# Layer 2's cross attention in a four-layer decoder: the product of decayed scores and values with its operands exchanged

### What is the reference?

```python
ig = (x @ Wi + bi); fg = (x @ Wf + bf)            # gates, one for each head and row
log_D = log_fg + ig                                # from cumulative sums, lower triangle
D = exp(log_D - max_log_D)
qk = einsum('bhsd,bhtd->bhst', qh, kh) / sqrt(dh)
C = qk * D                                         # the decayed scores
normalizer = maximum(abs(C.sum(-1)), exp(-max_log_D))
h = einsum('bhst,bhtd->bhsd', C / (normalizer + EPS), vh)   # the mix
hn = (h - mean(h)) * rsqrt(var(h) + EPS) * ln_scale
```

### What was edited?

The mix exchanges its operands. The values, padded with zeros from 17 to 32 columns for each head, are stationary, and the decayed scores move, 128 columns for each head; four heads go to the four column groups of the array. The result has a head's columns on the partitions, so ScalarE copies the bank to `raw`, and four transposes bring it back to rows in the bank that the normalization reads. The mix writes to the bank of the first scores, so the next scores wait for the copy. The mix's pieces wait for the second and the fourth of VectorE's products, where each had waited for its own. The spots for the floor's columns move into the padding.

```diff
-        ctxT, v1 = ph.sb("ctxT", [128, 2, C, 128]), ph.sb("v1", [128, 2, H, d + 1])
+        ctxT, v1 = ph.sb("ctxT", [128, 2, C, 128]), ph.sb("v1", [128, 2, H, WIDE])
+        raw = ph.sb("raw", [128, 512])
...
-        COLS = 288
+        raw_bank, COLS = bank[2], d + 4
+        m = mix_bank[:, :].rearrange("p (h e) -> p h e", h=H)
...
-            def mix(b, odd, r):
-                pe.wait_ge(weighed.sem, weighed.after(b, r + 1))
+            def mix(b, odd, i):
+                pe.wait_ge(weighed.sem, weighed.after(b, 2 * (i % 2) + 2))
                 for j in range(4):
-                    h = head(r, j)
-                    last = pe.matmul(mix_bank[:, h * (d + 1):(h + 1) * (d + 1)], Cm[:, r, j * 128:(j + 1) * 128],
-                                     v1[:, odd, h, :], start=True, stop=True)
-                last.then_inc(mixed.sem, 1)
+                    r, k = 2 * (i % 2) + j // 2, 2 * (i // 2) + j % 2
+                    last = pe.matmul(raw_bank[32 * j:32 * j + 32, i * 128:(i + 1) * 128], v1[:, odd, 4 * i + j, :],
+                                     Cm[:, r, k * 128:(k + 1) * 128], start=True, stop=True, tile_position=(0, 32 * j))
+                if i == 3:
+                    last.then_inc(mixed.sem, 1)
+
+            def turn_raw(b):
+                pe.wait_ge(raw_ready.sem, raw_ready.after(b))
+                turn_tensor(kit, pe, mix_bank, raw, 4).then_inc(raw_turned.sem, 1)
...
-                    for r in range(R):
-                        mix(b + 1, 1 - odd, r)
+                    for i in (0, 2, 1, 3):
+                        mix(b + 1, 1 - odd, i)
                 if gate:
                     make_v(b + 2, odd)
+                    if middle:
+                        pe.wait_ge(raw_ready.sem, raw_ready.after(b + 1))
                     score(b + 2, odd)
+                if middle:
+                    turn_raw(b + 1)
...
+            def keep_raw(b):
+                act.wait_ge(mixed.sem, mixed.after(b))
+                act.copy(raw[:, :], raw_bank[:, :]).then_inc(raw_ready.sem, 1)
...
                 if last:
                     roots(b)
+                if middle:
+                    keep_raw(b + 1)
                 if gate:
                     keep_v(b + 2, odd)
...
             def norm_first(b, odd, next_columns):
-                dve.wait_ge(mixed.sem, mixed.after(b))
+                dve.wait_ge(raw_turned.sem, raw_turned.after(b))
```

More of the change, by code:

```diff
@@ L2302, in L2_xattn @@
     d = D // H
-    R = 4
+    R, WIDE = 4, 32
     EPS = 1e-6
@@ L2332, in L2_xattn @@
             ph.batch_sem(n) for n in ("v_made", "v_kept", "scored", "used", "var_ready", "var_log", "root_ready"))
-        exponents, dec_ready, weighed, mixed = (ph.batch_sem(n, R) for n in ("exponents", "dec_ready", "weighed", "mixed"))
+        exponents, dec_ready, weighed = (ph.batch_sem(n, R) for n in ("exponents", "dec_ready", "weighed"))
+        mixed, raw_ready, raw_turned = (ph.batch_sem(n) for n in ("mixed", "raw_ready", "raw_turned"))
         exponent_bank, score_bank, mix_bank, in_bank = (bank[1], bank[7]), bank[2:6], bank[6], bank[0]
-        COLS = 288
+        raw_bank, COLS = bank[2], d + 4
+        m = mix_bank[:, :].rearrange("p (h e) -> p h e", h=H)
         head = lambda r, j: 8 * (j // 2) + 2 * r + j % 2
@@ L2388, in turn_columns @@
                 pe.wait_ge(expm_ready.sem, expm_ready.after(b))
-                pe.matmul(mix_bank[:, COLS:COLS + H], gates[:, 2, :], kit.ident[:, 0:H], start=True, stop=True).then_inc(cols_turned.sem, 1)
-            def mix(b, odd, r):
-                pe.wait_ge(weighed.sem, weighed.after(b, r + 1))
+                pe.matmul(m[:, :, COLS], gates[:, 2, :], kit.ident[:, 0:H], start=True, stop=True).then_inc(cols_turned.sem, 1)
+            def mix(b, odd, i):
+                pe.wait_ge(weighed.sem, weighed.after(b, 2 * (i % 2) + 2))
                 for j in range(4):
-                    h = head(r, j)
-                    last = pe.matmul(mix_bank[:, h * (d + 1):(h + 1) * (d + 1)], Cm[:, r, j * 128:(j + 1) * 128],
-                                     v1[:, odd, h, :], start=True, stop=True)
-                last.then_inc(mixed.sem, 1)
+                    r, k = 2 * (i % 2) + j // 2, 2 * (i // 2) + j % 2
[6 more added lines that the diff above has]
+                turn_tensor(kit, pe, mix_bank, raw, 4).then_inc(raw_turned.sem, 1)
             def score(b, odd):
@@ L2484, in high @@
                 act.copy(parts[:, :, :], gates[:, 0:2, :]).then_inc(high_kept.sem, 1)
+            def keep_raw(b):
+                act.wait_ge(mixed.sem, mixed.after(b))
+                act.copy(raw[:, :], raw_bank[:, :]).then_inc(raw_ready.sem, 1)
             def columns(b, odd):
                 act.wait_ge(cols_turned.sem, cols_turned.after(b))
-                act.copy(col[:, odd, :], mix_bank[:, COLS:COLS + H]).then_inc(cols_ready.sem, 1)
+                act.copy(col[:, odd, :], m[:, :, COLS]).then_inc(cols_ready.sem, 1)
             def middles(b):
@@ L2503, in turn @@
             def turn(b, odd, at_b):
-                last, gate, entering = at_b >= 0, 0 <= at_b + 2 < B, at_b + 3 < B
+                last, middle, gate, entering = at_b >= 0, 0 <= at_b + 1 < B, 0 <= at_b + 2 < B, at_b + 3 < B
                 if gate:
@@ L2547, in _ @@
             step = Steps(dve, dve_own)
-            dve.memset(v1[:, :, :, :], 1.0).then_inc(made_once, 1)
+            step(dve.memset(v1[:, :, :, :], 0.0))
+            dve.memset(v1[:, :, :, d:d + 1], 1.0).then_inc(made_once, 1)
             weights.wait(dve)
@@ L2554, in _ @@
             pre_norm.finish(dve)
-            m = mix_bank[:, 0:H * (d + 1)].rearrange("p (h e) -> p h e", h=H)
             wide = lambda t: t[:, :].unsqueeze(2).to_broadcast([128, H, d])
```

### Where does the old version spend its time?

How to read it: one execution, slowest core, us unless ns; L and a number is a source line. 1 busy time by engine, 2 the same in 40 slices (tenths; PEclk the granted TensorE clock), 3 DMA queues, 4 the chain that set the end, 5 groups by cost and what they waited for, 6 DMA issues and landing times. The chain is left out here.

```text
span 3740.0 us, 76512 instructions
## 1 busy us (share of the span) xinstructions
PE 3101.1 (83%) x28272; PEld 2212.6 (59%) x28272; DVE 2337.9 (63%) x6170; ACT 1613.9 (43%) x4048; POOL 372.2 (10%) x461
## 2 busy tenths in 40 slices
PE   7899999834488799998998998388788779976898
PEld 6566666411266466666666656166677676765786
DVE  6655555488777666766666666776455228856663
ACT  2244434367544455555555555123344224433341
POOL 3000000000043111111111111000000100000110
PEclk9899999855599899999999999699676899999899
DMA  2000000000130000000000000300000000000813
GB/s 99 31 17 23 16 23 15 2 0 0 67 97 1 4 1 3 1 1 3 1 1 3 1 1 2 97 1 1 11 7 6 0 0 1 0 23 23 222 37 106
DMA packets 94866, 88.75 MB, mean 24 GB/s; under 512 B 17440, under 2 KB 83681, under 8 KB 94177
## 3 DMA queue, kind: packets, MB, share of 16 engines
q1 hardware_dynamic: 88496, 77.74, 7.0%
q10 hardware_dynamic: 5808, 7.41, 0.6%
q0 software_dynamic: 384, 1.05, 0.1%
HBM read 77.79 MB, written 8.39 MB: 23 GB/s over the span
## 5 line engine op out<-in xcount | busy, mean ns | idle before, releaser
L3152 PE MATMUL bank<-L1w_w,L1x_xqT 128*128 128x512 f32 x640 | 304.5, 599 | 2.1 <-DVE L1x_xqT L3420 2.1
L3426 DVE TENSOR_REDUCE L1x_ssq<-L1x_square 128x4 f32<-128x512 f32 x192 | 131.6, 685 | 185.5 <-ACT L1x_square L3279 179.6
L1048 DVE TENSOR_REDUCE L0x_top<-bank 128x4 f32<-128x512 f32 x256 | 159.3, 684 | 104.1 <-PE bank L974 101.0
L1033 ACT ACTIVATE L0x_P<-bank,L0x_level 128x512 f32<-128x512 f32 x256 | 155.1, 688 | 157.8 <-PE bank L994 157.8
L3378 POOL TENSOR_TENSOR L1x_square<-L1x_square,L1x_total 128x512 f32<-128x512 f32 x128 | 133.1, 1039 | 604.1 <-DVE L1x_total L3454 604.1
L890 DVE TENSOR_TENSOR x_sb<-x_sb,bank 128x256 f32 (+1 forms) x112 | 47.0, 420 | 230.8 <-PE bank L208 187.5
L3303 ACT ACTIVATE L1x_square<-bank,L1x_top 128x128 f32<-128x128 f32 x512 | 182.0, 375 | 19.8 <-DVE L1x_top L3448 19.8
L3213 PE MATMUL bank<-L1w_wp,L1x_catb 128*128 128x256 bf16 x1536 | 188.4, 273 | 0.1
L3279 ACT ACTIVATE L1x_square<-bank 128x512 f32<-128x512 f32 x192 | 114.8, 598 | 146.7 <-PE bank L3152 146.7
L3152 PEld LDWEIGHTS bank<-L1w_w,L1x_xqT 128*128 128x128 f32 x640 | 115.4, 192 | 99.5 <-issue 95.2
L3213 PEld LDWEIGHTS bank<-L1w_wp,L1x_catb 128*128 128x128 bf16 x1536 | 150.2, 98 | 35.2 <-issue 17.1
(11 more groups left out here) (652 smaller groups left out, 7460.7 us busy)
## 6 DMA issues: line engine op xcount, KB each, us to landing
L0x_mask<-in_maskrows SPq DMA_DIRECT2D x16, 512.0 KB, 3.5
L3f_wgu<-in_L_ffn_Wg SPq DMA_DIRECT2D x8, 704.0 KB, 9.4
L3f_wgu<-in_L_ffn_Wu SPq DMA_DIRECT2D x8, 704.0 KB, 10.7
L1a_wp_quarter<-in_L_xattn_wproj SPq DMA_DIRECT2D x4, 1024.0 KB, 5.8
L3x_ctxT<-in_ctxT SPq DMA_DIRECT2D x32, 128.0 KB, 2.1
L3f_wd<-in_L_ffn_Wd SPq DMA_DIRECT2D x8, 512.0 KB, 9.7
turned_sends<-L3r_sendT ACTq DMA_DIRECT2D x16, 256.0 KB, 2.0
L3e_sends<-turned_sends SPq DMA_DIRECT2D x16, 256.0 KB, 2.9
```

The source lines that it names most:

```text
L1033: act.activation(self.P[:, i % 2, r, :], self.work_bank[r][:, :], ACT.Exp, bias=self.level[:, :]).then_inc(self.p_ready.sem, 1)
L1048: dve.tensor_reduce(self.top[:, s, 16 * c + 4 * r:16 * c + 4 * r + 4], self.work_bank[r][:, :].rearrange("p (h k) -> p h k", h=4), X, ALU.max,
L3152: last = pe.matmul(made_bank[n % 4][:, :], inputs(SOURCE[n], k), w[:, k, 4 * n:4 * n + 4, :], start=(k == 0), stop=(k == C - 1))
L3426: dve.tensor_reduce(ssq[:, 4 * n:4 * n + 4], square[:, (n + 2) % 3, :].rearrange("p (h e) -> p h e", h=4), X, ALU.add).then_inc(sum_ready. ...
```

### How fast was the old version?

| | before |
|---|---|
| time, median of 3 runs | 3738.2 us (3735.26 to 3740.01) |
| profiled execution: its time, its span | 3741.95 us, 3740.0 us |
| TensorE matmul busy, share of the span | 3101.1 us, 83% |
| TensorE weight load busy | 2212.6 us, 59% |
| VectorE busy | 2337.9 us, 63% |
| ScalarE busy | 1613.9 us, 43% |
| granted TensorE clock, mean of the span | 0.899 |

### What was expected?

TensorE's in-order work was taken to bound the stage. Net 1.0 us a turn, with the clock's gains about 5.1 together, less 0.5 for VectorE, gave 69 us over 15 turns, 3669 us; forecast 3682, range 3655 to 3728.

### What happened to the run time?

The edit saved 1.8% of the run time.

The changed kernel takes 3671.6 us (median of 4 runs, 3669.14 to 3672.97), against 3739.11 us (3735.26 to 3741.9) for the kernel before beside it: a ratio of 0.982, with a 95% interval of 0.9808 to 0.9833. That is 67.5 us less, on a forecast of 3682 us (3655 to 3728).

The account below looks back on a forecast made before the run.

Parts of the forecast that it names:

- Four column groups overlap, and the mix ends 2.2 us earlier.: In layer 2's cross attention mix: 32 passes in 1.08 us instead of 4.28, ending 2.2 us earlier behind VectorE's last product.
- The copy of the raw bank hides beside the values' product.: After the mix: ScalarE's copy of the raw bank runs during the values' product, so it adds no time.
- The four transposes lie on TensorE's path, 0.6 us at full clock, 1.2 at half.: New transposes back to rows in each turn: they add 0.60 us to TensorE's path at full clock, 1.2 at half.
- Net 1.0 us a turn at the old clock.: Each turn: shorter mix less transposes at the unchanged clock saves 1.0 us, 15 us over 15 turns, giving 3723 us.
- A dense mix keeps the clock up, and two stretches of 7.0 us shrink by 3.5.: Stretches of 3.22 and 3.80 us behind the mix: at full clock they shrink by 3.5 us, the transposes by 0.6.
- VectorE gives back 0.5 us.: In each turn: VectorE's normalization and products follow each other without a gap, which takes some 0.5 us off the gain.
- Up for most turns but not all,: Over the stage's turns: remaining gaps of about 1 us keep the clock from full in some, so 3682 instead of 3669 us.
- The way to the other side that was named: New gaps hold the clock at half in exponents and mix too, costing 2.4 and 1.1 us: 3775 us; slower: chance 0.06.

### Why was the prediction right?

The main cause is TensorE's clock. The old mix loaded 128 columns of weights 32 times a turn and moved 17 columns for each; behind it the granted clock stood at 0.50 (1.2 GHz) through the values, the scores, the transposes and the gates, and averaged 0.70 over a turn of 16.92 us. With the operands exchanged the clock is 1.00 (2.4 GHz) in such a turn and 0.99 over all 15, and the turn is 12.11 us. With the old operand order kept, all its weight loads kept, and only the moving side widened to 64 columns, the clock also stayed at 1.00 and a turn took 12.92 us. So 4.0 of the 4.8 us that a turn lost are the clock, and 0.8 us are the exchange itself. In the same layout 32 moving columns instead of 64 let the clock fall again in many turns and made the stage 25.4 us longer, so it is the few moving columns that pull it down. By what mechanism they do it, no run shows.

The Trainium skill, in "TensorE: Matmul & The Clock Gate", section "HAM oscillation — how this bites in real kernels", tells of a clock that falls in waits for data. This trace shows a case beside it: the fall began inside 4.1 us in which TensorE was busy from end to end (4.10 us busy, clock 0.86), while an added idle wait of 1.65 us a turn left the clock at 1.00 in 13 of 15 turns.

The steps of the prediction, one by one:

- "Four column groups overlap, and the mix ends 2.2 us earlier." The overlap is right: 32 passes in two pieces of 0.64 us. The wait for VectorE's last product was seen too, 0.78 us. From its start to that of the values the mix took 4.12 us before and takes 2.00 now, waits included, and it begins 0.14 us later in the turn: 1.98 us less. Of these 0.58 us are the clock (the old mix takes 3.54 us where the clock stays full), so at full clock the shorter mix is worth 1.4 us.
- "The copy of the raw bank hides beside the values' product." Nearly: the scores start 0.78 us behind the values' start, and 0.63 without the copy, so 0.15 us shows.
- "The four transposes lie on TensorE's path, 0.6 us at full clock, 1.2 at half." They take 0.49 us of it. With the entering batch's transposes ahead of them, a steady turn took 11.78 us instead of 12.12, which shows that at least 0.34 of the 0.49 us was on the path.
- "Net 1.0 us a turn at the old clock." At full clock the sum is 1.54 - 0.14 - 0.15 - 0.49 + 0.05 = 0.81 us, which is 12.92 - 12.11. The 1.54 is 3.54 - 2.00, and the 0.05 us is the shorter way from the transposes to the gates. What the exchange would be worth at half clock was not run.
- "A dense mix keeps the clock up, and two stretches of 7.0 us shrink by 3.5." The clock is worth 4.0 us a turn, read from the mix widened to 64 columns. Of these some 3.2 us lie in the stretches that the step names, the values and scores and the gates (0.5 + 0.9 + 1.7), 0.6 in the mix itself, and 0.25 between the transposes and the gates. The step was right, and its size a little high.
- "VectorE gives back 0.5 us." This term was too large: in the turn at 2771.49 its last product ended at 2775.85, where the last decay (done at 2775.11) and one product of 0.69 us allow 2775.80. So VectorE gave back 0.05 us.
- "Up for most turns but not all," which put 13 us between the sum of 3669 us and the forecast of 3682. Too cautious: every stretch of 50 us from 2650 to 2800 has 1.00.

Added up, the forecast has 4.6 us a turn and the traces 4.8. The two are close in part by luck: the mix was put 0.2 us too high and the 0.15 us of the copy at nothing, while the 0.5 us taken off for VectorE was nearly all too much. From the start of the first mix to the start of the last, the 15 turns took 69.3 us less and not 15 times 4.8, since two turns of the kernel before took only 14.5 and 14.2 us.

The way to the other side that was named, a clock held at half by the new gaps, did not come: the clock stayed up with the gaps of the new turn, and with a further wait added, which left TensorE idle for a third of the stage, it still held in 13 of 15 turns. The only run slower than the kernel before was the new mix with the old narrow passes run behind it: 3752.69 us.

What stays open: why 32 moving columns gave turns of both kinds, why an added wait cost the clock in two turns of 15, and why the narrow passes added to the new mix cost the clock only until the gates, where in nearly all turns of the kernel before it stayed down through them. The times also spread by something outside the 15 turns. The first gates of the stage start at 2626.5 us in one execution of the kernel after and at 2631.5 in another. A further 4 us come from the entry of the stage, before any mix: from the first gates to the first mix the kernel after took 14.8 us in one run and 18.5 in another, with clocks of 1.00 and 0.60 in the 20 us around it.

### What carries over to other kernels?

When a float32 matmul loads 128 columns of weights for a few moving ones, look at the granted clock behind it, not only at its own length: here the passes took 3.54 us a turn at full clock, and the fall of the clock another 0.6 us in them and 3.4 us in everything that followed. Try the cheap remedy first and read the clock again: widening the moving side to 64 columns took a few lines, made the passes no longer (3.54 us either way), and gave 58 us where the rewrite gave 63 to 67. Between the two lie 13 us of stage (195.1 and 182.2). Then exchange the operands if the small side fits a column group, and put the transposes back to rows where the engine waits anyway.

### What was not expected of the hardware?

- Busy share and clock went opposite ways in these kernels: TensorE 14.77 of 16.92 us busy at a clock of 0.70, and, in the new kernel with a wait added, 33.13 of 50 us busy at 1.00.
- Moving 64 instead of 17 columns behind a 128-column float32 load cost nothing: 3.54 us for 32 passes from the mix's start to the next operation's, with 17, with 64 and with up to 128 columns, each at full clock. The Trainium skill, in "TensorEngine Tiling (Array Packing)", section "Instruction Overhead", says that a matmul with one moving column takes as long as one with 60. These runs do not test that rule, since passes of up to 128 columns took no longer either. The weight loads were busy for all of the 3.54 us with up to 128 columns, which points to the load as what bounds a pass here; no run changed the load alone.
- Putting two heads of one column group next to each other made 16 passes take 0.67 us instead of 0.65, where 16 passes on the whole array take 2.03 us (the gates). The Trainium skill, in "TensorEngine Tiling (Array Packing)", section "Key Properties", has the tiles of the array load and multiply independently, and the trace agrees: it was wrong to expect that this hangs on the order of neighbours.
